# A fused block in chunks: joined rank and B/C product, work moved between engines, and a reordered start

**Trace summary.** One profiled execution on the slowest core, in us unless ns is written; L12 is line 12 of the kernel. 1 busy time (PEld: TensorE's weight loads), 2 busy tenths in 40 slices (PEclk: granted clock), 3 DMA queues, 4 the chain that ended last, 5 costly groups with the idle time before them and its releaser, 6 DMA issues.

```text
span 3044.2 us, 53491 instructions
## 1 busy us (share of the span) xinstructions
PE 2796.4 (92%) x18791; PEld 2192.2 (72%) x18791; DVE 2709.3 (89%) x3613; ACT 1809.8 (59%) x4212; POOL 1993.6 (65%) x1875
## 2 busy tenths in 40 slices
PE   4777899999999999999999999999999999999888
PEld 3556677776877777787777768777777877777655
DVE  6359898999999999998999899999999989999992
ACT  6255656565565656556565655656565565656551
POOL 2165676757677675767777576776757677775761
PEclk9888899999999999999999999999999999999888
DMA  6010101001010100101010010101001010100100
GB/s 252 28 32 18 32 22 36 18 22 43 15 39 22 36 18 22 43 17 37 21 36 18 22 43 15 39 22 36 18 22 43 17 38 22 36 18 22 35 29 8
DMA packets 53313, 99.88 MB, mean 33 GB/s; under 512 B 7804, under 2 KB 9144, under 8 KB 52536
## 3 DMA queue, kind: packets, MB, share of 16 engines
q1 hardware_dynamic: 53048, 96.45, 10.1%
HBM read 87.78 MB, written 8.65 MB: 32 GB/s over the span
## 4 chain that ended last, share of the span: by engine, by line
PE 64%; DVE 20%; issue 6%; ACT 3%; POOL 1%; DVEq 0%; ACTq 0%; POOLq 0%
PE ps L1415 17%; PE ps L1426 14%; PE ps L1438 11%; PE ps L1377 10%; DVE h L1164 8%; PE ps L1491 6%; DVE y L1190 4%; DVE xc L1233 2%; PE ps L1447 2%; PE ps L1454 2%; PE ps L1464 2%; DVE act L1206 1%; DVE act L1198 1%; DVE xw L1256 1%; ACT ps L880 1%
## 5 line engine op out<-in xcount | busy, mean ns | idle before, releaser
L647 POOL TENSOR_TENSOR h<-u,bb 128x1024 f32<-128x1024 f32 x512 | 1222.1, 2387 | 305.5 <-PE ps L1377 298.4
L880 ACT ACTIVATE ps<-delta,a_neg 128x255 f32<-128x255 f32 x2048 | 882.4, 466 | 664.1 <-DVE h L1164 662.2
L1164 DVE TENSOR_TENSOR_SCAN h<-ps,h 128x512 f32<-128x512 f32 x1024 | 1191.8, 1205 | 33.3 <-POOL h L651 17.6
L1190 DVE SCALAR_TENSOR_TENSOR y<-ps,ccur,y 128x512 f32<-128x512 f32 x960 | 670.3, 739 | 46.9 <-PE ps L1377 45.9
L1377 PE MATMUL ps<-ident,h 128*128 128x128 f32 x4096 | 564.1, 280 | 97.4 <-DVE y L1190 93.2
L1377 PEld LDWEIGHTS ps<-ident,h 128*128 128x128 f32 x4096 | 475.7, 144 | 183.8 <-issue 80.4
L1415 PE MATMUL ps<-xh,q_gate 128*128 128x256 f16 x2048 | 462.4, 273 | 37.5 <-DVE act L1198 22.6
L1415 PE MATMUL ps<-xh,q_up 128*128 128x256 f16 x2048 | 466.6, 275 | 15.9 <-DVE xl L1103 12.9
L1415 PE MATMUL ps<-xl,q_up 128*128 128x256 f16 x2048 | 466.7, 275 | 0.0
L1415 PE MATMUL ps<-xl,q_gate 128*128 128x256 f16 x2048 | 462.1, 273 | 0.0
L742 POOL TENSOR_TENSOR hl<-act,hh 128x512 f16<-128x512 f32 x256 | 300.9, 1178 | 233.5 <-ACT hh L905 233.5
(11 more groups left out here) (133 smaller groups left out, 3449.4 us busy)
## 6 DMA issues: line engine op xcount, KB each, us to landing
bb<-b_scratch SPq DMA_DIRECT2D x224, 256.0 KB, 3.2
xs<-in_L_attn_resid_dram SPq DMA_DIRECT2D x17, 512.0 KB, 3.8
out_dram<-xs SPq DMA_DIRECT2D x16, 512.0 KB, 4.3
wraw<-in_L_ffn_W_up_dram SPq DMA_DIRECT2D x4, 1024.0 KB, 8.9
wraw<-in_L_ffn_W_gate_dram SPq DMA_DIRECT2D x4, 1024.0 KB, 13.1
wraw<-in_L_ffn_W_down_dram SPq DMA_DIRECT2D x4, 1024.0 KB, 14.2
w_in<-in_L_attn_W_in_dram SPq DMA_DIRECT2D x1, 2048.0 KB, 21.6
w_skip<-in_L_attn_W_skip_dram SPq DMA_DIRECT2D x1, 2048.0 KB, 8.8
```

The costliest lines, as they stand in the source:

```text
L647: pl.tensor_tensor(h[:, s % RING, :, :], u[:, :, :], bb[:, planes_of(s) % 2, s % PLANES:s % PLANES + 1, :].broadcast_to([P, HE, CH]), ALU. ...
L880: ins = ac.activation(abar[r][:, e, 1:], delta[:, k, 1:], ACT.Exp, scale=a_neg[:, k, n:n + 1])
L1164: v.tensor_tensor_scan(hr, abar[r].rearrange("p e t -> p (e t)"), hr, 0.0, ALU.mult, ALU.add).then_inc(scanned, 1)
L1190: ins = v.scalar_tensor_tensor(out=yy, in0=hT[:, t, :], scalar=cc, in1=yy, op0=ALU.mult, op1=ALU.add)
```

**Old kernel.**

| | before |
|---|---|
| median of 3 runs | 3043.34 us (3043.31 to 3052.29) |
| the profiled execution's own time | 3045.95 us |
| its span | 3044.2 us |
| TensorE, matmul (PE) | 2796.4 us, 92% |
| VectorE (DVE) | 2709.3 us, 89% |
| GpSimd (POOL) | 1993.6 us, 65% |
| ScalarE (ACT) | 1809.8 us, 59% |
| granted TensorE clock, mean | 0.975 |

**Reference program.**

```python
def ffn(x):                       # wu, wg, wd: ternary_quant(W) = clip(round(W/s), -1, 1) * s, s = mean|W|
    return einsum('bse,de->bsd', silu(x @ wu.T) * (x @ wg.T), wd)      # 512 -> 2048 -> 512

def attn(resid):
    rn = rmsnorm(resid) * norm_w
    skip, x_in = rn @ W_skip, rn @ W_in                                # 512 -> 1024
    x = silu(causal_conv4(x_in) + conv_b)
    delta = softplus(x @ W_delta_1 @ W_delta_2 + b_delta_2)            # rank 128
    Bm, Cm = x @ W_B, x @ W_C                                          # 16 columns each
    # h = h * exp(delta * A) + delta * x * B ;  y = sum_n h * C        # scan over 1024 tokens, 16 states
    return resid + ((y + x * W_D) * silu(skip)) @ W_out

x = x + 0.5 * ffn(layernorm(x))
x = x + attn(layernorm(x))
x = x + 0.5 * ffn(layernorm(x))
```

**Patch.**

- The products with W_delta_1 (128 columns) and with W_B and W_C (32 columns), before two jobs (D1 and BC), are one job (DB) with the tokens on the partitions; the rank part is transposed back by a job DT, which also transposes B.
- In one half of the channels the convolution's farthest tap is written by ScalarE to a buffer and added by GpSimd. The product of y and the gate goes from VectorE to GpSimd. Of the eight pairs of hidden units, one pair in each feed-forward is gated by GpSimd from a copy that ScalarE makes.
- At the start, the first tokens are loaded ahead of the weights, and their norm stands ahead of the weights' passes; the next chunk's norm is taken at slot 19 of the fill and not at 29; the softplus of the first chunk is taken half by half, and VectorE forms its delta and u.
- The tables of slots are laid anew in all phases.

```diff
-    ["T1_0", "T1_1", ("OM_0", 0, 4)],
-    ["U1_0", "G1_0"],
-    ["U1_1", "G1_1"],
+    ["T1_0", "T1_1", ("OM_0", 0, 4), "U1_0"],
+    ["G1_0", "U1_1"],
+    ["G1_1", "U1_2"],
...
-    [("DN2_0", 5, 8), "D1", "G2_5"],
-    ["D2_0", "BC", ("DN2_0", 8, 9)],
-    ["D2_1", "U2_6"],
-    ["G2_6", "D2_2", "U2_7", "D2_3", "G2_7"],
+    ["G2_5", "DB", ("DN2_0", 2, 5)],
+    ["DT", ("DN2_0", 5, 8)],
+    ["D2_0", "D2_1", "U2_6"],
+    ["G2_6", "D2_2", ("DN2_0", 8, 9), "U2_7", "D2_3", "G2_7"],
...
+FAR_ON_POOL = [1]
+POOL_PAIRS = {1: [6], 2: [4]}
+GATES = 2
-XD_0 = 2
-XD_1 = 8
+XD_0 = 3
+XD_1 = 11
+NEXT_LN_FILL = 19
-MASK_0 = 24
-MASK_H = 0
+MASK_0 = 27
+MASK_H = 1
...
+                if far_on_pool(ph, half):
+                    xx = xc[:, half * HE:(half + 1) * HE, TAPS - 1:]
+                    pl.tensor_tensor(xx, xx, far_tap[half][:, :, TAPS - 1:], ALU.add).then_inc(far_added, 1)
...
+                pl.tensor_tensor(act[:, p % ACTS, :], act[:, p % ACTS, :], gates[:, g % GATES, :],
+                                 ALU.mult).then_inc(hidden_gated, 1)
...
-                v.tensor_tensor(gz[:, qb, :], yx, gz[:, qb, :], ALU.mult).then_inc(z_ready, 1)
+                pl.tensor_tensor(gz[:, qb, :], xw[:, qb, :], gz[:, qb, :], ALU.mult).then_inc(z_ready, 1)
...
+            def softplus_log_half(half):
+
+                mag = tmp_h if half == 0 else ln1[:, :, :]
...
+                ac.activation(mag, mag, ACT.Exp, scale=-1.0).then_inc(sp_step, 1)
+                need(sc, sp_step, 2 * half + 1)
+                ac.activation(mag, mag, ACT.Ln, bias=1.0).then_inc(sp_step, 1)
...
-                for e in range(EB):
-                    ins = te.matmul(pp[:, 0:CH], w_d1[:, e, :], xc[:, e, :], start=(e == 0), stop=(e == EB - 1))
-                ins.then_inc(bank_ready[bk], 1)
...
-                        ins = te.matmul(pp[:, t * 2 * N:(t + 1) * 2 * N], xc[:, e, t * P:(t + 1) * P], w_bc[:, e, :],
+                        ins = te.matmul(pp[:, t * DB_COLS:(t + 1) * DB_COLS], xc[:, e, t * P:(t + 1) * P], w_db[:, e, :],
                                         start=(e == 0), stop=(e == EB - 1))
+                ins.then_inc(bank_ready[bk], 1)
+
+            def delta_b_T(ph, i):
+
+                bk, pp = opened(ph, i, "DT")
+                used(ph, i, "DB", "DT")
+                for t in range(TB):
+                    te.transpose(pp[:, t * P:(t + 1) * P], dbn[:, t, 0:DD], ident[:, :])
+                for t in range(TB):
+                    ins = te.transpose(pp[0:N, CH + t * P:CH + (t + 1) * P], dbn[:, t, DD:DD + N], ident[:, :])
                 ins.then_inc(bank_ready[bk], 1)
```

More of the change, by code:

```diff
@@ L32 @@
 HE = EB // 2
-CONV_STEPS = (TAPS - 1) * 2 - 1
+DB_COLS = DD + 2 * N
 STEPS = 2 * N
@@ L64 @@
 FILL_SLOTS = [
-    ["T1_0", "T1_1"],
+    ["T1_1", "T1_0"],
     ["U1_0", "G1_0"],
+    ["U1_1", "G1_1"],
+    ["U1_2", "G1_2"],
+    ["U1_3", "G1_3", "U1_4"],
+    ["G1_4"],
+    ["U1_5", "G1_5"],
+    ["U1_6", "G1_6"],
+    ["U1_7", "G1_7"],
+    [("DN1_0", 0, 16), ("DN1_1", 0, 16)],
+    [],
+    [],
+    ["Tp_1", "Tp_0"],
+    [],
+    [("IN_2", 0, 2), ("IN_3", 0, 2)],
+    [("IN_0", 0, 2)],
+    [("IN_1", 0, 2)],
+    [],
+    [],
+    ["DB", "DT"],
+    [],
+    ["D2_0", "D2_1"],
+    [],
+    ["D2_2", "D2_3"],
+    [],
+    [],
+    [],
+    [],
+    [],
+    [],
+    [],
+    [],
+]
+LOOP_SLOTS = [
[31 rows of a table added]
+    [],
+]
+FIRST_SLOTS = [
+    ["T1_1"],
+    ["T1_0"],
+    [],
+    ["U1_0"],
+    ["G1_0"],
     ["U1_1", "G1_1"],
@@ L73 @@
     ["U1_7", "G1_7"],
[L74 to L79, removed]
+    [("DN1_0", 0, 10)],
+    [("DN1_0", 10, 16), ("DN1_1", 0, 4)],
+    [("DN1_1", 4, 16)],
+    [("SK_0", 0, 2)],
+    [("SK_1", 0, 2)],
+    [("SK_2", 0, 2)],
+    [("SK_3", 0, 2)],
+    ["Tp_1", "Tp_0", ("IN_2", 0, 1)],
+    [("IN_2", 1, 2)],
+    ["YT_0", "YT_1", ("IN_3", 0, 2)],
     [("IN_0", 0, 2)],
@@ L176 @@
     ["U2_5", "G2_5"],
-    [],
[L178 to L182, removed]
+    ["U2_6"],
+    ["YT_0", "YT_1"],
+    ["G2_6"],
+    ["U2_7", ("DN2_0", 0, 3)],
+    [("DN2_0", 3, 12), "G2_7"],
+    [],
     [("DN2_1", 0, 8)],
[L184 to L187, removed]
+    [("DN2_0", 12, 16)],
+    [("DN2_1", 8, 11)],
+    [("DN2_1", 11, 14)],
+    [("DN2_1", 14, 16)],
     [],
@@ L294, with far_on_pool, conv_steps, far_no @@
 JOBS = {(ph, p): [n for n in ORDER[ph] if BANK_OF[ph][n] == p] for ph in PHASES for p in range(NBANK)}
+def far_on_pool(ph, half):
+    return ph != "fill" and half in FAR_ON_POOL
+def conv_steps(ph, i, turns):
+    full = (TAPS - 1) * 2 - 1
+    if ph == "fill":
+        return full * turns
+    each = [full - 2 * far_on_pool(ph, 1 - k // 2) for k in range(QT)]
+    return QT * full + i * sum(each) + sum(each[:turns])
+def far_no(i, half):
+    return len(FAR_ON_POOL) * i + FAR_ON_POOL.index(half)
 def job_no(ph, i, name):
@@ L308, in job_no, with phase_of @@
     return p, before
+def phase_of(c):
+    return "first" if c == 0 else ("last" if c == NCH - 1 else "loop")
 def ffn_run(ph, i, kind):
@@ L317, in ffn_run, with gate_no @@
     return 2 * i + (kind - 1) if ph == "loop" else (2 * NCH - 2 if ph == "last" else 2 * NCH - 1)
+def gate_no(ph, i, kind, p):
+    done = {"fill": (0, 0), "first": (1, 0), "loop": (i + kind, i - 1), "last": (NCH, NCH - 2), "drain": (NCH, NCH - 1)}[ph]
+    return sum(len(POOL_PAIRS[k]) * n for k, n in zip((1, 2), done)) + POOL_PAIRS[kind].index(p)
 def ln_run(ph, i, kind):
@@ L427, in macaron_kernel @@
         relu1 = sb("relu1", [P, HE, CH])
+        gates = relu1[:, :, :].rearrange("p (g e) t -> p g (e t)", g=GATES)
         xc = sb("xc", [P, EB, CH])
@@ L557, in store_b @@
                 c = i + 1
-                bk, before = job_no(ph, i, "BT")
+                bk, before = job_no(ph, i, "DT")
                 sp.wait_ge(bank_used[bk], before + 1)
@@ L639, in u_times_b @@
                 if s % N == 0:
-                    u_of(i, half, S)
+                    if S:
+                        u_of(i, half, S)
                     need(pool, u_ready, 2 * i + half + 1)
@@ L751, in u_of, with gated @@
                                  xc[:, half * HE:(half + 1) * HE, :], ALU.mult).then_inc(u_ready, 1)
+            def gated(ph, i, q):
+                bk, before = job_no(ph, i, f"YT_{q}")
+                need(pool, bank_used[bk], before + 1)
+                gate = f"SK_{q}"
+                if q < 2:
+                    bk, before = job_no(ph, i, gate)
+                else:
+                    bk, before = job_no(phase_of(i - 1), i - 1, gate)
+                need(pool, bank_used[bk], before + 1)
+                qb = slice(2 * q, 2 * q + 2)
+                pl.tensor_tensor(gz[:, qb, :], xw[:, qb, :], gz[:, qb, :], ALU.mult).then_inc(z_ready, 1)
             def x_times_d(i, half):
@@ L764, in run @@
                 scan = "SK_0" in has
-                if ph == "first":
-                    scan_columns()
+                next_ln = NEXT_LN_FILL if ph == "fill" else NEXT_LN
                 for s in range(STEPS):
@@ L783, in run @@
                         x12(ph, i)
-                    if after(ph, "D2_3", 2, s):
+                    if ph != "fill" and after(ph, "D2_3", 2, s):
                         softplus(i + 1, 0)
-                    if after(ph, "D2_3", 3, s):
+                    if ph != "fill" and after(ph, "D2_3", 3, s):
                         first_state(i + 1, 0)
@@ L794, in run @@
                             x_times_d(i, half)
-                    if s == NEXT_LN and "T1_0" in has:
+                    if s == next_ln and "T1_0" in has:
                         rstd(ph, i, "n")
@@ L900, in tanh_up, with gate_copy @@
                 ac.activation(act[:, p % ACTS, :], pp, ACT.Tanh, scale=tanh_sc[:, 0:1]).then_inc(tanh_ready, 1)
-            def hidden_high(ph, i, kind, p):
-                bk, before = job_no(ph, i, f"G{kind}_{p}")
-                need(sc, bank_used[bk], before + 1)
+            def gate_copy(ph, i, kind, p):
+                g = gate_no(ph, i, kind, p)
+                if ph != "fill":
+                    need(sc, delta_ready, 2 * min(i, NCH - 1) + 2)
+                need(sc, hidden_gated, g - GATES + 1)
+                bk, pp = ready(ph, i, f"G{kind}_{p}")
+                ac.activation(gates[:, g % GATES, :], pp, ACT.Copy, scale=HID_SCALE).then_inc(bank_used[bk], 1)
+            def hidden_high(ph, i, kind, p):
+                if p in POOL_PAIRS[kind]:
+                    need(sc, hidden_gated, gate_no(ph, i, kind, p) + 1)
+                else:
+                    bk, before = job_no(ph, i, f"G{kind}_{p}")
+                    need(sc, bank_used[bk], before + 1)
                 ac.activation(hh[:, 2 * p:2 * p + 2, :], act[:, p % ACTS, :].rearrange("q (f t) -> q f t", f=2),
@@ L930, in conv_tanh, with delta_b_c @@
                 need(sc, edge_added, 2 * c + turn(half) + 1)
+                if far_on_pool("fill" if c == 0 else "loop", half):
+                    need(sc, far_added, far_no(i, half) + 1)
```

(39 more changed lines are left out.)

254 lines of the change are left out of this document (110 added, 144 removed), and 26 rows, old and new, of tables (BEFORE, LOOP_SLOTS).

**Effect.** The kernel now needs 2.2% less time.

The kernel after takes 2978.41 us (median of 4 runs, 2977.4 to 2982.67) against 3044.32 us for the kernel before on the same chips: ratio 0.9781, 95% interval 0.9761 to 0.98, so it is 66 us faster. Its profiled span is 2980.9 us against 3044.2, 63.3 us less.

What follows compares the result with a forecast made beforehand. The prediction took TensorE to bound the loop, with VectorE last in some stretches. From 3043 us it took 36 (joined product), 30 (VectorE relief) and 14 (start), giving about 2963 us, range 2925 to 3005.

Steps and rivals of the forecast that it cites:

- TensorE bounds the loop, so its 2.4 us a chunk are kept: Loop: joining two products, less two more transposes, saves TensorE 2.4 us a chunk, all kept; 36 us over 15 chunks.
- TensorE is at full clock: Loop: TensorE was counted busy 173.06 of 180 us at full clock, with no term for a slower clock.
- Of VectorE's 6.2 us only what TensorE idles can be had, I take 2: Loop: work moved to GpSimd relieves VectorE of 6.2 us a chunk; 2 us a chunk counted as gain, 30 us.
- The start gives 14 us: Ahead of the loop: earlier norms, half the softplus and one product on VectorE save 14 us.
- The end gives little: End of the kernel: little gain expected, no figure given.
- The way to slower: Loop: GpSimd's in-order work delays scans 5 us a chunk, 75 us against 50 gained, about 3068 us; slower: chance 0.07.

**Why the prediction was right, and where its steps failed.**

**The outcome and its main cause.** The kernel became 66 us faster (ratio 0.9781), of which the predicted 2963 us asked for 80; 2978 us lies in the range. The main cause is in the loop, where a chunk takes 173.86 us instead of 177.58. It takes three parts together: the work moved off VectorE, the joined product, and the table of slots laid for both. TensorE's time saved counts only where VectorE is not last, and the product moved off VectorE is one that under the new table would stand behind GpSimd's operations on SBUF (1.50 instead of 0.69 us). Taken out of the kernel after, the move of the work costs 64 us, the gate product's move alone 72 us, the join 39 us, and the new table of the loop 113 us. Put into the kernel before, the join alone gave 0.05% and the gate product's move alone 0.07%, and both intervals hold no change at all.

**"TensorE bounds the loop, so its 2.4 us a chunk are kept": the size nearly right, the reason wrong.** The joined product was forecast at 4.3 us and takes 4.61; against 6.94 us for the two it replaces, and 0.2 us for two more transposes, that is 2.1 us. The busy time of TensorE fell by 1.60 us a chunk. But that TensorE was busy 96% of the loop did not make it the only bound. With the join alone in the kernel before, the chunk took 177.60 us against 177.58: TensorE was idle 0.91 us more, waiting for VectorE's y and xc, and 1.3 us more went to operations that now fell into a stretch at half clock. Only with VectorE relieved did the work count in full: with the product taken apart in the kernel after, TensorE was busy 2.17 us a chunk more and the chunk 2.22 us longer. The step that failed is "it is kept".

**"TensorE is at full clock": not kept, and counted as nothing.** The forecast read the clock from one stretch of the kernel before (1.00) and took it for the kernel after. There TensorE's granted clock stood at half for 3.41 us in 11 of 12 loop chunks, against 2 of 12 before, and such a chunk is 1.3 us longer than the one without (173.96 against 172.66; before 178.98 against 177.31). At full clock throughout a chunk went from 177.3 to 172.7 us, 4.6 less, where the forecast asked for 4.4.

**"Of VectorE's 6.2 us only what TensorE idles can be had, I take 2": the sum right by luck, the price of the work wrong.** TensorE's idle time fell from 6.95 to 4.82 us, by 2.13. The forecast saw it idle where VectorE's activation pairs and convolution come last; the waits ahead of the hidden products did go (from 41 us over 12 chunks to 0.2), but the largest, for y, was not named and grew from 34.0 to 56.8 us. But with the moved work given back to VectorE under the new table, the idle time went to 9.17 us and the chunk to 178.11, a difference of 4.25 us, twice the step. The step took the gate product at its 0.74 us. In the kernel before it is that short (median 0.693 us, longest 0.828) because it starts beside no GpSimd operation, or in the last 0.3 us of one. Under the new table it starts in the middle of GpSimd's long operations on SBUF and stands until they end: median 1.496 us, up to 2.428, and with this product alone back on VectorE the kernel took 3051.25 us, 72 us more than after. The other way round, moving this product in the kernel before took 2.74 us a chunk off VectorE and gave 0.23 us (0.8 between chunks at full clock). Also, 1.0 us of the 6.7 that VectorE was relieved of was no part of the forecast: a mask over the convolution's history, which stood behind GpSimd in the kernel before (median 1.164 us), took 0.158 us in the new one. The price of a piece of work was read from a schedule in which it was cheap, and used in one where it is not.

**"The start gives 14 us": right in size.** By the marker of the second chunk it is 13.7 us. The first scan starts 24.4 us earlier, but the interval to the next marker is 9.4 us longer; TensorE is busy 2.3 us more in it, and the rest was not taken apart. With the early norm of the next chunk, the softplus by halves and VectorE's delta and u undone, the second marker moved back by 9.1 us and the kernel was 16 us dearer.

**"The end gives little": it costs a little.** From the last marker to the end it is 213.6 us against 209.0. No run took this apart; it stays open whether the table of the last chunk or work pushed to the end does it.

**The sum.** Forecast: 36 and 30 us in the loop, 14 at the start, 80 in all. By the markers: 54.2 us in the loop, 13.7 at the start, -4.6 at the end: 63.3 us of span. Of the 17 us between them 12 are in the loop and 5 at the end. In the loop the stretches at half clock explain it: nine more of them in 12 chunks at 1.3 to 1.7 us each come to about 0.9 us a chunk, some 13 us over the 14 intervals (an estimate). That the two reasons in the loop were wrong did not show in the sum, since the change brought both parts and a table made for them; the forecast gave that table no term. In this the good sum was luck.

**The way to slower** that was named (GpSimd in its order holds up what hangs on it) is real: with the old table of the loop and all else as in after, the kernel took 3092.13 us, 47 us more than before. There, by the trace of the same kernel with the new constants (3099.67 us), the low part of a pair gated by GpSimd came up to 3.7 us too late for the down product, 12 times in 12 chunks, 43.9 us of TensorE's waits. The new table has that part of the down product two slots later. That was not weighed in the prediction beyond a chance of 0.07, though the tables were the longest part of the diff.

**What stays open.** The new table of the loop without either relief was not run, so its own share cannot be given; with the join but without the move it stands at 178.11 us a chunk, against 177.60 for the join in the old table, which is no gain. Nor were the tap and the gated pairs moved back alone: with the gate product back a chunk took 178.62 us, with all of the moved work back 178.11, so that the tap and the pairs are worth anything on GpSimd is not shown. What makes TensorE's clock fall in one chunk and not in the next, with the same wait before it, is open too. With the old table and the constants of after a chunk took 182.48 us, 8.6 more than after; TensorE stood 3.7 of them in that one wait, and the rest was not taken apart.

**What to carry to other kernels.**

Where two engines are each busy over 90% of a loop (here 96% and 94%), relieving one of them may give nothing in the kernel's time, and both together with a new order much; test such parts together and take one out at a time, as adding one at a time hides their worth (0.05% added alone, 39 us when taken out). A duration holds for the neighbours it was read beside: before pricing an operation of VectorE on two SBUF tiles, look how long GpSimd's operation still has to run at the moment it starts, and give such operations to GpSimd itself when they collide. And before taking a saving on TensorE as lost or kept, compare chunks with the same granted clock: a stretch at half clock cost 1.3 to 1.7 us here, more than half of what the join saved. And when work moves to an engine with a list in order, move the consumer in the list as well, or the gain turns into a wait.

**What was not expected of the hardware.**

- The product of two SBUF tiles, 128x512 f32, took 0.69 us where no GpSimd operation was running as it started. Started while one ran (44 of 64 times with the gate product alone back on VectorE) it ended 0.54 to 0.55 us after that one's end, 1.5 to 2.4 us in all; where GpSimd had its next operation ready, this took 2.82 instead of 2.36 us. A sum with one input in PSUM, of the same size, took 0.66 to 0.68 us beside the same GpSimd work.
- In one and the same kernel, with the same work and the same waits, one loop chunk had a stretch of 3.41 us at half TensorE clock and took 173.96 us, and the next had none and took 172.66 us. With the join alone in the kernel before, all 12 chunks had such a stretch, and in the kernel before 2 of 12.
- A product with 32 passes of 160 columns took 4.61 us, 0.144 us a pass, against 0.109 us for a pass of 32 columns and 0.216 us for one of 256 columns: between the two, a little above the line through the columns alone (0.135).
- One of the four executions of the kernel after with the loop's old table and old constants took 11568.99 us, and that is the execution the trace is of. Its records give a granted clock of 1.00 throughout, but TensorE was busy 11468.5 of 11567.2 us, its transposes of the states took 771 ns on average instead of 278, its hidden products 769 to 774 ns instead of 273 to 275, while VectorE's scan took 1205 ns as ever. The same program took 3091.91 to 3096.25 us in its other three. No other kernel here showed this, and its cause is not known.
